# Smaller first loads in a new order, split batch-norm powers and new engine orders in an eight-core graph-attention and expert kernel

### What is the reference?

```python
def reference(x, adj, ...):                       # x 8 x 2048 x 128, adj 8 x 2048 x 2048
    h = layernorm(x)
    Wh = (h @ W).reshape(B, C, 64, 128)           # blocks of 64 positions
    e = leaky(Wh @ a, 0.2)
    scores = softmax(diagonal_blocks(adj) * e[..., :, None])
    out = scores @ Wh
    y = leaky(out @ W1 + b1, 0.01)
    y = leaky(y @ W2 + b2, 0.01) @ W3 + b3
    x = x + (layernorm(y + out) * ln_g + ln_b)
    h = layernorm(x)
    w = softmax(mean_over_batch(h) @ Wr + br)     # router weights, 8 experts, one set per position
    h1 = relu(bn1(h @ E1[e] + c1[e]))             # every expert e, on every token
    h2 = relu(bn2(h1 @ E2[e] + c2[e]))
    return x + sum_e w[e] * (h2 @ Eo[e] + bo[e])
```

### What was edited?

The first loads are cut and put in another order. The input of group 0 comes in two halves, with a semaphore each. The packed weights come in three transfers where there were two: `wt` and `a` (129 columns, was 257), then batch norm, `w1`, `w3t`, `b3`, `b1`, `b2` and `w2` (594 columns), and last the rows `lng`, `lnb`, `wr`, `br`, `bo` (400 columns), which have a semaphore of their own. The load of `xt` for group 1 moves behind those of `tok_in` for group 1 and `e1t`. The centred weights `w_c`, `ww1` and `w3_c` lie in one tile, filled by one copy of 384 columns in `ends` in place of one of 256 (`w_copy`) and one of 128. The batch-norm powers are taken for each layer in a stage of its own (`bn1`, `bn2`), 8 columns at a time in place of 16. The second fold of `e1_pairs` on GpSimd is gone, and VectorE's `sums1` reduces 64 columns an expert in place of 32. The spread of router weights runs on VectorE in all groups; before, groups 1 to 3 had it on GpSimd. All four lists of stages are changed from start to end, and TensorE's has six more `warm` matmuls ahead of the first expert. The diff, cut to its core (of each list the first lines; the last 8 rows of the four lists differ in the same way):

```diff
-for _name, _width in (("wt", P), ("w1", P), ("a", 1), ("bn", 5 * 2 * NE), ("w2", P), ("lng", P), ("lnb", P), ("b1", 1),
-                      ("b2", 1), ("wr", NE), ("br", NE), ("bo", P), ("w3t", P), ("b3", P)):
+for _name, _width in (("wt", P), ("a", 1), ("bn", 5 * 2 * NE), ("w1", P), ("w3t", P), ("b3", P), ("b1", 1), ("b2", 1),
+                      ("w2", P), ("lng", P), ("lnb", P), ("wr", NE), ("br", NE), ("bo", P)):
     PACK[_name] = slice(_at, _at + _width)
     _at += _width
 PACK_WIDTH = _at
 PACK_FIRST = PACK["a"].stop
+PACK_SECOND = PACK["w2"].stop
...
-SPREAD_ON_POOL = (1, 2, 3)
+SPREAD_ON_POOL = ()
...
-        w_ready_sb = sb("w_ready_sb", [P, 2 * P])
-        w_c, ww1 = w_ready_sb[:, 0:P], w_ready_sb[:, P:2 * P]
-        w3_c = sb("w3_c", [P, P])
+        w_ready_sb = sb("w_ready_sb", [P, 3 * P])
+        w_c, ww1, w3_c = (w_ready_sb[:, k * P:(k + 1) * P] for k in range(3))
...
+            half = GB * P // 2
             sp.dma_start(packed[:, 0:PACK_FIRST], pack[:, 0:PACK_FIRST]).then_inc(s.w_landed, 16)
-            sp.dma_start(tok_in[0][:, 0:GB * P], tok[0][:, 0:GB * P]).then_inc(s.x0_landed, 16)
-            sp.dma_start(tok_in[0][:, GB * P:], tok[0][:, GB * P:]).then_inc(s.tok0_landed, 16)
-            sp.dma_start(packed[:, PACK_FIRST:], pack[:, PACK_FIRST:]).then_inc(s.pack_landed, 16)
-            sp.dma_start(xt[1][:, :], xt_in[0]).then_inc(s.xt1_landed, 16)
+            sp.dma_start(tok_in[0][:, 0:half], tok[0][:, 0:half]).then_inc(s.x0_landed, 16)
+            sp.dma_start(tok_in[0][:, half:2 * half], tok[0][:, half:2 * half]).then_inc(s.x0_rest_landed, 16)
+            sp.dma_start(tok_in[0][:, 2 * half:], tok[0][:, 2 * half:]).then_inc(s.tok0_landed, 16)
+            sp.dma_start(packed[:, PACK_FIRST:PACK_SECOND], pack[:, PACK_FIRST:PACK_SECOND]).then_inc(s.pack_landed, 16)
             sp.dma_start(tok_in[1][:, :], tok[1]).then_inc(s.tok1_landed, 16)
             sp.dma_start(flat(e1t), e1t_in).then_inc(s.e1_landed, 16)
+            sp.dma_start(xt[1][:, :], xt_in[0]).then_inc(s.xt1_landed, 16)
+            sp.dma_start(packed[:, PACK_SECOND:], pack[:, PACK_SECOND:]).then_inc(s.rows_landed, 16)
...
                     pe.wait_ge(s.wt_centred, 1)
                     pe.matmul(WA_PSUM, wt_c[:, :], a_col, start=True, stop=True).then_inc(s.wa_done, 1)
+                if name == "ends":
+
+                    pe.wait_ge(s.pack_landed, 16)
                     pe.wait_ge(s.centre_ready, 1)
                     pe.matmul(W_PSUM[:, 0:P], wt_c[:, :], centre[:, :], start=True, stop=True)
-                    pe.matmul(W_PSUM[:, P:2 * P], wt_c[:, :], w1, start=True, stop=True).then_inc(s.w_done, 1)
-                if name == "ends":
-
-                    pe.wait_ge(s.pack_landed, 16)
-                    pe.wait_ge(s.w_ready, 1)
-                    pe.matmul(W3_PSUM, w3t, centre[:, :], start=True, stop=True)
+                    pe.matmul(W_PSUM[:, P:2 * P], wt_c[:, :], w1, start=True, stop=True)
+                    pe.matmul(W_PSUM[:, 2 * P:3 * P], w3t, centre[:, :], start=True, stop=True)
                     pe.matmul(B3_PSUM, b3, centre[:, :], start=True, stop=True).then_inc(s.ends_done, 1)
                 if name == "x0_turn":
...
-                if name == "w_copy":
-                    act.wait_ge(s.w_done, 1)
-                    act.activation(w_ready_sb[:, :], W_PSUM, ACT.Copy).then_inc(s.w_ready, 1)
                 if name == "ends":
                     act.wait_ge(s.ends_done, 1)
-                    act.activation(w3_c[:, :], W3_PSUM, ACT.Copy).then_inc(s.w3_ready, 1)
+                    act.activation(w_ready_sb[:, :], W_PSUM, ACT.Copy).then_inc(s.w_ready, 1)
...
                     pool.tensor_scalar(var_col[:, :, :], v_col, BN_EPS, None, ALU.add).then_inc(s.bn_var, 1)
                     pool.tensor_tensor(t_col[:, :, :], c_col, m_col, ALU.subtract).then_inc(s.bn_step, 1)
+                if name in ("bn1", "bn2"):
+                    l, t_ready = (0, s.t_ready) if name == "bn1" else (1, s.t2_ready)
+                    bn_rstd, s_ready, t_step = ((s.bn_rstd, s.s_ready, s.t_step), (s.bn_rstd2, s.s2_ready, s.t2_step))[l]
                     pool.wait_ge(s.bn_var, 1)
                     pool.wait_ge(s.consts_ready, 1)
-                    pool.tensor_tensor(rs_col[:, :, :], var_col[:, :, :], neg_half[:, :].rearrange("p (l e) -> p l e", l=2),
-                                       ALU.pow).then_inc(s.bn_rstd, 1)
-                if name == "bn2":
-                    pool.wait_ge(s.bn_rstd, 1)
-                    pool.tensor_tensor(s_col[:, :, :], g_col, rs_col[:, :, :], ALU.mult).then_inc(s.s_ready, 1)
-                    pool.wait_ge(s.s_ready, 1)
+                    pool.tensor_tensor(rs_col[:, l, :], var_col[:, l, :], neg_half[:, 0:NE], ALU.pow).then_inc(bn_rstd, 1)
+                    pool.wait_ge(bn_rstd, 1)
+                    pool.tensor_tensor(s_col[:, l, :], g_col[:, l, :], rs_col[:, l, :], ALU.mult).then_inc(s_ready, 1)
+                    pool.wait_ge(s_ready, 1)
                     pool.wait_ge(s.bn_step, 1)
-                    pool.tensor_tensor(t_col[:, :, :], t_col[:, :, :], s_col[:, :, :], ALU.mult).then_inc(s.t_step, 1)
-                    pool.wait_ge(s.t_step, 1)
-                    pool.tensor_tensor(t_col[:, :, :], t_col[:, :, :], be_col, ALU.add).then_inc(s.t_ready, 1)
+                    pool.tensor_tensor(t_col[:, l, :], t_col[:, l, :], s_col[:, l, :], ALU.mult).then_inc(t_step, 1)
+                    pool.wait_ge(t_step, 1)
+                    pool.tensor_tensor(t_col[:, l, :], t_col[:, l, :], be_col[:, l, :], ALU.add).then_inc(t_ready, 1)
...
                 if name == "e1_sum":
                     pool.wait_ge(s.e1_landed, 16)
                     pool.tensor_tensor(e1_pairs[:, :, :], e1t[:, :, 0:C], e1t[:, :, C:P], ALU.add).then_inc(s.e1_paired, 1)
-                    pool.wait_ge(s.e1_paired, 1)
-                    pool.tensor_tensor(e1_pairs[:, :, 0:C // 2], e1_pairs[:, :, 0:C // 2], e1_pairs[:, :, C // 2:C], ALU.add
-                                       ).then_inc(s.e1_fours, 1)
...
 PE_ORDER = order("""
-    warm.7 x0_turn.0 x0_turn.1 wprep fdot.0 fdot.1 warm.1 fdot.2 turn.0 ends turn.1 mix.0 mix.1 mlp1.0 mlp1.1 zmix.0
-    warm.1 mlp2.0 mlp2.1 zmlp.0 zmix.1 zmlp.1 fdot.3 fdot.4 turn.2 e1_turn.0 mix.2 e1_turn.1 mlp1.2 zmix.2 x_turn.0
-    x_turn.1 mlp2.2 L1.0 L1.1 zmlp.2 router.0 L1.2 L1.3 L2.0 rw_turn.0 L2.1 y_bias.0 route.0 L1.4 L1.5 x1_turn.0
-    L2.2 L2.3 L3.0 L1.6 L3.1 L2.4 turn.3 L1.7 x_turn.2 mix.3 L2.5 L1.8 mlp1.3 router.1 L1.9 L2.6 mlp2.3 L2.7 zmix.3
...
+    warm.7 x0_turn.0 wprep x0_turn.1 fdot.0 fdot.1 warm.1 ends turn.0 turn.1 mix.0 warm.1 mix.1 fdot.2 mlp1.0 mlp1.1
+    warm.1 mlp2.0 mlp2.1 warm.1 zmix.0 zmlp.0 zmix.1 zmlp.1 fdot.3 turn.2 warm.1 fdot.4 warm.1 mix.2 e1_turn.0
+    e1_turn.1 mlp1.2 warm.1 zmix.2 x_turn.0 x_turn.1 warm.1 mlp2.2 router.0 L1.0 L1.1 zmlp.2 route.0 L2.0 L1.2 L2.1
...
 ACT_ORDER = order("""
-    xt0.0 xt0.1 wa_copy w_copy leaky.0 leaky.1 exp.0 leaky.2 exp.1 ends e1_abs.0 mix.0 mix.1 bn_abs e1_abs.1
-    leaky1.0 leaky1.1 leaky2.0 leaky2.1 exp.2 square.0 square.1 e1_fold.0 dots e1_fold.1 mix.2 e2_hi.0 e1_hi.0
-    e1_hi.1 leaky1.2 eo_hi.0 xt.0 xt.1 eo_hi.1 e2_hi.1 leaky2.2 h1.0 h1.1 feat.0 feat.1 square.2 ex.0 h1.2 exp.3
-    h1.3 rw_t.0 h2_relu.0 y_bias.0 route.0 h2_relu.1 h1.4 h2_hi.0 h1.5 h2_hi.1 h2_relu.2 h2_relu.3 x1t.0 h1.6 x1n.2
...
+    wa_copy xt0.0 xt0.1 leaky.0 leaky.1 exp.0 exp.1 ends bn_abs e1_abs.0 mix.0 mix.1 e1_abs.1 leaky.2 leaky1.0
+    leaky1.1 leaky2.0 leaky2.1 exp.2 square.0 square.1 e1_fold.0 e1_fold.1 dots eo_hi.0 mix.2 e2_hi.0 e1_hi.0
+    e2_hi.1 leaky1.2 e1_hi.1 xt.0 xt.1 feat.0 feat.1 leaky2.2 ex.0 h1.0 h1.1 square.2 route.0 h2_relu.0 h1.2
...
 DVE_ORDER = order("""
-    steady centre probs_zero w_centre stats_a.0 stats_a.1 mask weigh.0 weigh.1 probs.0 probs.1 pt.0 pt.1 stats_a.2
-    b3 sums1 weigh.2 stats_a.3 unit probs.2 gain.0 gain.1 x1.0 pt.2 stats_c.0 x1.1 stats_c.1 x1n.0 e1_lo.0 x1n.1
-    e1_lo.1 x_lo.0 x_lo.1 weigh.3 feat.0 feat.1 h1_lo.0 h1_lo.1 logit.0 gain.2 rw.0 spread.0 h1_lo.2 h1_lo.3 x1.2
-    h2.0 h2.1 h1_lo.4 stats_c.2 h2.2 probs.3 h1_lo.5 pt.3 h2.3 h1_lo.6 x_lo.2 feat.2 h1_lo.7 h2.4 logit.1 h2.5 rw.1
...
+    steady probs_zero centre w_centre stats_a.0 stats_a.1 mask weigh.0 weigh.1 probs.0 probs.1 pt.0 pt.1 b3
+    stats_a.2 sums1 weigh.2 unit stats_a.3 probs.2 gain.0 gain.1 x1.0 pt.2 stats_c.0 x1.1 stats_c.1 stats_a.4 x1n.0
+    x1n.1 e1_lo.0 feat.0 feat.1 x_lo.0 x_lo.1 e1_lo.1 logit.0 rw.0 spread.0 h1_lo.0 h1_lo.1 weigh.3 gain.2 h2.0
...
 POOL_ORDER = order("""
-    consts rw_zero rstd_a.0 rstd_a.1 bn bn2 e1_sum rstd_a.2 size xb.0 e2_scale.0 scale1 rstd_b.0 rstd_b.1 e2_scale.1
-    rstd_c.0 rstd_c.1 rstd_a.3 e2_lo.0 e2_lo.1 eo_lo.0 eo_lo.1 rstd_b.2 xb.1 h2_lo.0 h2_lo.1 rstd_c.2 xb.2 xb.3
-    h2_lo.2 spread.1 h2_lo.3 h2_lo.4 rstd_a.4 rstd_b.3 h2_lo.5 h2_lo.6 h2_lo.7 rstd_c.3 residual.0 h2_lo.8
```

(98 more changed lines are left out.)

23 lines of the change are left out of this document (5 added, 18 removed).

### Where does the old version spend its time?

The page is one execution under the profiler, slowest core; times in us unless marked ns, Lnnn a source line. Parts: engine busy times, 40 slices in busy tenths (PEclk is TensorE's granted clock), DMA queues, the critical chain, the costliest instruction groups (busy, mean ns, idle before and its releaser), DMA issues.

```text
span 121.4 us, 2042 instructions; the slowest of 8 cores (119.6 to 121.4 us)
## 1 busy us (share of the span) xinstructions
PE 110.7 (91%) x546; PEld 77.1 (63%) x546; DVE 90.8 (75%) x255; ACT 97.2 (80%) x248; POOL 86.7 (71%) x117
## 2 busy tenths in 40 slices
PE   5965799799999989999899999999999999999990
PEld 1645667676656656587576668677655667677760
DVE  5742466898989985997998976996959771687652
ACT  4240698999999959967988999668699998999920
POOL 5239589989891995199799636969509689399950
PEclk9996799999999999999999999999999999999999
DMA  3999981000000000000000002000020000002002
GB/s 79 189 262 271 321 292 76 5 3 0 0 0 0 0 0 5 0 0 0 3 0 3 0 5 86 0 0 0 0 86 0 0 5 0 3 0 86 3 0 86
DMA packets 2603, 5.68 MB, mean 47 GB/s; under 512 B 288, under 2 KB 800, under 8 KB 2592
## 3 DMA queue, kind: packets, MB, share of 16 engines
q1 hardware_dynamic: 2592, 5.56, 15.6%
HBM read 4.51 MB, written 1.05 MB: 46 GB/s over the span
## 4 chain that ended last, share of the span: by engine, by line
PE 42%; ACT 19%; POOL 16%; issue 10%; DMA 7%; DVE 4%; SPq 1%; DVEq 0%; POOLq 0%; ACTq 0%
POOL h_lo L1064 9%; DMA xt<-in_xt_dram 7%; PE Y L587 4%; PE Z L570 4%; PE Y L582 4%; PE Y L581 4%; PE Z L573 4%; PE Z L571 4%; PE Z L556 3%; PE Z L560 3%; PE Z L557 2%; ACT scores L635 2%; ACT h_hi L729 2%; ACT Z L735 2%; PE Z L442 2%
## 5 line engine op out<-in xcount | busy, mean ns | idle before, releaser
L1064 POOL TENSOR_TENSOR h_lo<-h,h_hi 128x512 fp32r<-128x512 f32 x31 | 39.3, 1289 | 13.7 <-ACT h_hi L741 13.6
L924 DVE TENSOR_TENSOR h<-Z,route 128x512 f32<-128x512 f32 x32 | 21.7, 687 | 9.6 <-ACT Z L735 6.2
L735 ACT ACTIVATE Z<-Z,t_col,s_col 128x512 f32<-128x512 f32 x32 | 23.5, 752 | 1.4 <-PE Z L573 1.3
L915 DVE SCALAR_TENSOR_TENSOR h_lo<-Z,h_hi 128x512 fp32r<-128x512 f32 x32 | 21.3, 684 | 2.2 <-ACT h_hi L729 2.1
L741 ACT ACTIVATE h_hi<-h 128x512 fp32r<-128x512 f32 x32 | 19.9, 634 | 2.0 <-DVE h L924 1.0
L729 ACT ACTIVATE h_hi<-Z 128x512 fp32r<-128x512 f32 x32 | 18.6, 597 | 0.4 <-PE Z L560 0.3
L570 PE MATMUL Z<-h_hi,e_hi 128*128 128x512 f32 x32 | 16.1, 503 | 0.0
L581 PE MATMUL Y<-h_hi,eo_hi 128*128 128x512 f32 x32 | 13.6, 424 | 0.0
L587 PE MATMUL Y<-h_lo,eo_hi 128*128 128x512 f32 x32 | 13.0, 405 | 0.1
L573 PE MATMUL Z<-h_lo,e_hi 128*128 128x512 f32 x32 | 12.7, 396 | 0.0
L582 PE MATMUL Y<-h_hi,eo_lo 128*128 128x512 f32 x32 | 12.7, 395 | 0.0
(11 more groups left out here) (182 smaller groups left out, 251.2 us busy)
## 6 DMA issues: line engine op xcount, KB each, us to landing
tok_in<-in_tok_dram SPq DMA_DIRECT2D x3, 384.0 KB, 11.3
xt<-in_xt_dram SPq DMA_DIRECT2D x3, 256.0 KB, 11.4
out_dram<-out_sb SPq DMA_DIRECT2D x3, 256.0 KB, 2.0
e1t<-in_e1t_dram SPq DMA_DIRECT2D x1, 512.0 KB, 10.8
e<-in_e_dram SPq DMA_DIRECT2D x1, 512.0 KB, 11.6
eo<-in_eo_dram SPq DMA_DIRECT2D x1, 512.0 KB, 11.8
packed<-in_pack_dram SPq DMA_DIRECT2D x1, 433.0 KB, 6.7
tok_in<-in_tok_dram SPq DMA_DIRECT2D x1, 256.0 KB, 3.1
```

Source lines behind the costliest of these rows:

```text
L735: act.activation(Z2[:, i % 2, :], Z2[:, i % 2, :], ACT.Relu, bias=t_col[:, 1, e:e + 1], scale=s_col[:, 1, e:e + 1]).then_inc(s.h2_relu_rea ...
L915: dve.scalar_tensor_tensor(h1_lo[d][:, :], Z1[:, i % 2, :], 0.0, h1_hi[d][:, :].bitcast(F32), ALU.max, ALU.subtract).then_inc(s.h1_lo_read ...
L924: dve.tensor_tensor(by_batch(h2[i % Q_DEPTH]), Z2[:, i % 2, :].rearrange("p (b q) -> p b q", q=C), route[g % 2][:, e, :].unsqueeze(1).broa ...
L1064: pool.tensor_tensor(h2_lo[i % DEPTH][:, :], h2[i % Q_DEPTH][:, :], h2_hi[i % DEPTH][:, :].bitcast(F32), ALU.subtract).then_inc(s.h2_lo_re ...
```

### How fast was the old version?

| what | value |
|---|---|
| time, median of 2 runs | 122.54 us (122.15 to 122.93) |
| the profiled execution: its own time | 123.17 us |
| the profiled execution: span of its slowest core (core 2) | 121.4 us (all cores 119.6 to 121.4) |
| granted TensorE clock, mean by core | 0.986 to 1.000 |
| TensorE busy | 110.7 us, 91% of the span |
| ScalarE busy | 97.2 us, 80% |
| VectorE busy | 90.8 us, 75% |
| GpSimd busy | 86.7 us, 71% |
| DMA queue of the loads and stores | 5.56 MB, 15.6% of 16 engines' span |

### Faster or slower?

Faster: a run takes 1.5% less time than it did.

The kernel after took 121.16 us (median of 11 runs, 120.61 to 123.03), the kernel before 123.01 us beside it (10 runs). The ratio is 0.9846, with a 95% interval of 0.9815 to 0.9877: the change makes the kernel 1.5% faster. Each ratio compares only executions in the faster of two states, while the medians in us are of all executions. The profiled execution took 120.99 us, its slowest core (core 1) 119.2 us, all cores 118.0 to 119.2 us.

A forecast was written before the change was run, and what follows sets the result against it. The prediction took waits for loads and short links before the first expert, then gapless TensorE work, to set the end: 122.5 - 2.0 + 0.3 - 0.9 = 119.9 us, range 117.3 to 122.4 us.

The forecast's parts named there:

- faster by over 2%: Outcome class for the whole kernel's time, given chance 0.53, against 0.42 within 2% and 0.05 slower by over 2%.
- the one ahead of the experts: Before the first expert matmul: 2.0 us off, less 0.3 us for the later rows and xb.
- the one in the experts: In the experts: 0.9 us off from three spreads moved from GpSimd to VectorE and the new orders.
- what is saved ahead of the first expert should reach the end almost whole: After the first expert matmul, at about 30 us, TensorE is busy without a gap, so earlier savings pass on.
- The step ahead of the experts: Before the first expert, group 0's branch and e1t's branch both gain, and the smaller gain counts: 2.0 us.
- 2.4 us on one branch: Group 0 ahead of the experts: moving the dots of part 2 behind its mixing frees about 2.4 us.
- 0.3 us for the rows and `xb`: Ahead of the experts: the later rows and xb take 0.3 us back from the 2.0 us gain.
- The rival of the prediction: Late xt blocks group 0's multilayer stages, spreads delay low parts, front gain lost: 122.3 us; within 2% had chance 0.42.

The follow-up runs named there:

- e1t: Not a run: a buffer of the kernel, loaded ahead of the experts, whose sum follows its load.
- e1_lo: Not a run: a stage of the kernel in VectorE's list, ahead of the experts.

### Why was the prediction right in its range and wrong in its split?

The forecast was 119.9 us, made of 1.7 us gained ahead of the first expert, handed on whole, and 0.9 us in the experts, with a range of 117.3 to 122.4 us. Measured were 121.16 us and a ratio of 0.9846 (0.9815 to 0.9877). That is 1.85 us gained against the kernel before in the same runs, where 2.6 us were forecast. The direction was right and the range held the time; faster by over 2%, the likeliest class in the forecast, did not come about. That the time fell in a range of 5.1 us is in part luck: of the two terms, the one ahead of the experts came to nothing, and the one in the experts was too small and had another source.

**The main cause.** The gain is made in the experts, by the new lists of stages, which are also what lets the earlier loads count. Over the eight cores the first expert tile begins at 29.05 us in the median, before the change at 28.65 us; the last tile of the third layer begins at 114.65 us, before at 116.15 us. Between the two lie 85.6 us instead of 87.5 us. About 0.5 us of these 1.9 us is only the router matmul of group 0, which now stands ahead of the first tile. Two runs split the rest. With the loads put back as they were and all else changed, the ratio was 0.9935 (0.9897 to 0.9972): the lists, with the small changes beside them, gain 0.65% without the loads. The loads add 0.9% to that by the first measurement of the change, 0.7% by its second (0.9869, 0.9822 to 0.9917, whose interval meets that without the loads). With the new loads and the new front but the old expert lists, the first tile began at 27.25 us, 1.4 us early, and the kernel took 0.9992 of the time before (0.9965 to 1.0019): without the lists the front is worth nothing.

What the new lists do is seen in the chain of waits that ends last. In the slowest core of each of the six kernels with the old expert lists, GpSimd's low parts of the second layer hold 8 or 9% of the span on it and TensorE 29 to 51%. In the four with the new ones, in which no spread stands too late, TensorE holds 67 to 78%, and GpSimd's low parts are not among the lines listed. No run took them off the chain by themselves, so this is read from the chains alone. The gain comes after a quarter of the expert work: of the 288 expert matmuls the 73rd began at 56.4 us (before at 55.8 us), the 217th at 97.2 us (before at 98.6 us), in the median of the cores.

The clock is not the main cause, though the new list has six more `warm` matmuls: cores whose granted clock averaged 0.9975 or more spanned 119.9 to 120.2 us in the mean in the three sets of runs of the kernel before, and 118.6 to 118.7 us in the two of the kernel after.

**The step that failed: "what is saved ahead of the first expert should reach the end almost whole".** I read it from a stretch, 60 to 80 us, in which TensorE was counted as busy throughout. It was so counted after the change too, and yet began 107 matmuls there instead of 103; from the 73rd to the 217th of the expert matmuls it took 40.8 us instead of 42.8 us. So time counted as busy held waits for late operands. With the old lists the 1.4 us were gone by the third tile of layer 2 (37.6 us against 37.5 us before). With the new lists a delay does pass: the loads put back as they were moved the first tile by 0.65 us and the last by 0.55 us. So the reading was one of a list, not of the engine, and I used it across a change of all four lists.

**The step ahead of the experts: 2.4 us on one branch, 2.0 us taken as the smaller gain.** Both were read from the slowest core before, in which loads landed late and TensorE's clock had fallen. I reckoned that with the dots of part 2 moved behind the mixing of group 0, its branch would gain 2.4 us: over the cores the first transposition of probabilities began at 9.8 us instead of 10.8 us, 1.0 us earlier. For the load of e1t I reckoned 1.7 us, on the reading that its sum waits for it: it landed 1.1 us earlier in the median, but in five of eight cores the sum had waited for GpSimd's batch norm and not for the load. That the sum began 1.6 us earlier (11.4 us instead of 13.0 us) took both parts: in the new front with the power left whole it began at 12.5 us, and in the changed kernel with the loads put back at 12.7 us, after 0.8 to 1.7 us of waiting for e1t. `xb` then waited 0.2 to 1.3 us for the rows of the packed weights, put last, where I had put 0.3 us for the rows and `xb`.

With the old expert lists behind it the new front still brought the first tile 1.4 us early, near the 1.7 us of the forecast. The new lists spend this ahead of the first tile: VectorE makes the feature sums and `x_lo` before the last `e1_lo`, and TensorE does the router first. The router weights of group 0 are ready 3.0 us earlier for it (in the median their spread begins at 30.9 us, before at 33.85 us). Whether the earlier router is part of the gain is open: no run moved it alone, and after a quarter of the expert work nothing of a lead is seen.

**The experts.** The forecast of 0.9 us was made of three spreads, 1.04 us on GpSimd against 0.69 us on VectorE. That mechanism is at most a small part. With the spreads back on GpSimd in suitable places the changed kernel's last tile began at 114.7 us, with them on VectorE at 114.65 us, and the median of the eight cores' spans was 118.7 us, with them on VectorE 118.6 and 118.8 us in two measurements. The time was 0.9919 of before (0.9891 to 0.9947), between 0.5 and 0.7% more than with them on VectorE, so that a small gain in the slowest core is not ruled out. With the spreads alone moved to VectorE in the kernel before, it took 1.0317 of the time (1.0265 to 1.0369). What gained is mainly the order; which of its moves did was not tried one by one.

**What made lists and parts depend on each other.** VectorE instructions that read SBUF alone, most of them two tensors, were held where they met a 128x512 instruction of GpSimd. `x`, four of them, takes 1.20 us in GpSimd's pause and 3.76 us beside its low parts; `factor` takes 0.22 us or 1.09 us, `scores` 0.42 us or 1.46 us. VectorE instructions that read one operand from PSUM didn't show it: `h` and `h_lo` took 687 and 684 ns in the mean before and 687 and 685 ns after, with GpSimd busy for over 70% of the span. The Trainium skill says in the GPSIMD Engine Reference, under Specifications, that GpSimd's SBUF interfaces are shared with VectorE, with contention for instructions in a 2-port mode or with two SBUF inputs; the traces agree for two SBUF inputs, with the 1.20 and 3.76 us above. I had weighed the two engines by their slack, as if they ran apart. Every shift of a stage changes which instructions fall together, so the parts of this change that were tried with the old expert lists (the front, the dots of part 2, the spreads) gained nothing that could be measured or cost up to 3.2%. That the holds are the whole of these losses is not shown: no run removed a hold alone, and the changed kernel has some as well (its four `x` of part 2 took 2.14 us, before 1.13 us).

**The rival of the prediction**, that the front gain is given back by a late xt behind e1t and a VectorE delayed by the spreads, did not come about in the changed kernel: the dots of part 2 began at 12.35 us without a wait for xt, and TensorE waited 0.3 us for a spread.

### What carries over to other kernels?

An engine that is busy throughout a stretch can still be waiting there; before counting on a lead to pass, count how much of its work is done by a given time, and look at which operand sets each of the next few stages, on the helper engines too. When lists are reordered together with other changes, judge the whole: here the front alone gained nothing that could be measured, the moved spread alone lost 3.2%, and all together gained 1.5%. When work is moved between GpSimd and VectorE, look for what then runs beside VectorE instructions with two SBUF tensors, and take medians over the cores before reading a microsecond out of the slowest, which may be the one with late loads and a fallen clock.

### What did the runs show of the hardware?

- GpSimd holds VectorE: in the new front with rstd_b ahead of the low parts, an instruction (`factor`) that took 0.22 us in the kernel before took 1.09 us and ended within 0.01 us of GpSimd's. One with a single SBUF tensor and 64x8 elements was held too: `rw_hi`, 0.23 us in the kernel before, took 1.11 us beside `eo_lo` in the new front with the old lists, and ended at 34.22 us, GpSimd's at 34.20 us.
- A smaller power is cheaper by less than its share of columns: 16 columns took 2.92 us, 8 took 1.71 us on GpSimd.
- The cores of one execution begin the first expert as much as 1.8 us apart (28.2 to 30.0 us before), which is as large as the effect of the change.
